# Shorter leads between the row maxima and the attention of the first and last head quads

## The diff under test

Before, the maxima of every quad are ready nine slots ahead of its attention, and the list of units begins 22 slots ahead of slot 0. Now a table gives the first two quads a gap of 7 and 8 slots, the last four 8, 7, 6 and 6; the others keep 9. The units begin 20 slots ahead of slot 0, and the first side work begins at slot -67 in place of -69, so that its distance to the first unit stays 47 slots. The windows of units grow or shrink by the difference of two gaps: 12 slots for the second and third quad, 14 for quads 28 to 30, 13 for the others. The load of the maxima stays four slots behind their transposition, three for a gap of 6. The side work of the second batch keeps its slots.

```diff
-    LEAD = 22
+
+    GAP = {0: 7, 1: 8, 28: 8, 29: 7, 30: 6, 31: 6}
+    LEAD = TT + GAP.get(0, 9)
+
+    def ready(q):
+        return TT * q - GAP.get(q, 9) if q >= 0 else -LEAD
+
     CH = 512
...
-        "mT": (-9, 4, 17, 30),
...
         if b == 0:
-            ahead_of_all(-69)
+            ahead_of_all(-67)
...
         for g in range(NQ):
-            m0 = SLOTS * b + WHEN["mT"][g]
+            m0 = ready(NQ * b + g)
             at(m0, "mT", b, g)
             at(m0, "msplit", b, g)
-            at(math.floor(m0) + 4, "mload", b, g)
+            at(m0 + min(4, GAP.get(NQ * b + g, 9) - 3), "mload", b, g)
...
     for q in range(B * NQ):
-        window = range(TT * q - LEAD, TT * (q + 1) - LEAD)
+        window = range(ready(q - 1), ready(q))
...
-            count = max(0, min(3, want, UQ - given), UQ - given - 3 * (TT - 1 - i))
-            if q < NQ:
+            count = max(0, min(3, want, UQ - given), UQ - given - 3 * (len(window) - 1 - i))
+            if q < NQ and len(window) == TT:
                 count = FIRST_CHUNKS[q][i]
-            elif q < NQ * (B - 1):
+            elif NQ <= q < NQ * (B - 1) and len(window) == TT:
                 count = CHUNKS[q % NQ][i]
```

## The computation

```python
B, S, D, H, HD, TK = 8, 256, 128, 16, 8, 1601
x = layernorm(x + self_attention(x))            # with relative positions
q, k, v = heads(x @ Wq.T), heads(ctx @ Wk.T), heads(ctx @ Wv.T)
attn = softmax(q @ k.T / sqrt(HD), axis=-1)     # (B, H, 256, 1601)
x = layernorm(x + merge(attn @ v) @ Wo.T)
x = layernorm(x + experts(x))                   # 8 experts, capacity 1.25 * B * S / 8
```

## Where the time went without the edit

| | |
|---|---|
| time, median of 3 runs | 1044.71 us (1042.21 to 1048.0) |
| the profiled execution | 1044.44 us, span 1042.7 us |
| TensorE matmul busy | 931.3 us (89%) |
| VectorE busy | 753.7 us (72%) |
| ScalarE busy | 672.3 us (64%) |
| GpSimd busy | 378.2 us (36%) |
| maxima: reductions of 128x512 (line 1069) | 768 of 687 ns, 504.9 us |
| exp of 128x512 (line 914) | 832 of 601 ns, 465.4 us |
| granted TensorE clock, mean | 0.96 |

### Its profile

One profiled execution on the slowest core, in us unless ns is written; L12 is line 12 of the kernel. 1 busy time (PEld: TensorE's weight loads), 2 busy tenths in 40 slices (PEclk: granted clock), 3 DMA queues, 4 the chain that ended last, 5 costly groups with the idle time before them and its releaser, 6 DMA issues. The chain is left out here.

```text
span 1042.7 us, 23922 instructions
## 1 busy us (share of the span) xinstructions
PE 931.3 (89%) x8674; PEld 544.2 (52%) x8674; DVE 753.7 (72%) x1949; ACT 672.3 (64%) x1372; POOL 378.2 (36%) x542
## 2 busy tenths in 40 slices
PE   5345589999999999999999999999999999997593
PEld 4233255556655665556555655565556444443373
DVE  7333587777888787878787888788878888872263
ACT  3334247777777877787777777777777676676120
POOL 5416234342454235423542254335322200210165
PEclk9878899999999999999999999999999999999697
DMA  6965771775076516751576147613751112021230
GB/s 184 270 203 168 228 232 47 222 222 171 25 224 199 188 39 189 224 189 51 160 246 192 55 144 242 212 54 118 232 173 43 56 47 80 7 82 36 61 102 18
DMA packets 125233, 146.98 MB, mean 141 GB/s; under 512 B 10971, under 2 KB 110916, under 8 KB 122812
## 3 DMA queue, kind: packets, MB, share of 16 engines
q1 hardware_dynamic: 121803, 140.46, 42.9%
q0 software_dynamic: 1920, 4.39, 1.2%
q10 hardware_dynamic: 1392, 0.60, 0.2%
HBM read 91.28 MB, written 53.95 MB: 139 GB/s over the span
## 5 line engine op out<-in xcount | busy, mean ns | idle before, releaser
L1069 DVE TENSOR_REDUCE mx<-bank 128x1 f32<-128x512 f32 x768 | 504.9, 687 | 136.7 <-PE bank L1279 133.3
L914 ACT ACTIVATE pr<-bank 128x512 f32<-128x512 f32 x832 | 465.4, 601 | 172.9 <-PE bank L1279 164.5
L1279 PE MATMUL bank<-ks_raw,qs 128*128 128x512 bf16 (+1 forms) x1024 | 312.1, 338 | 19.4 <-DVE mx L1069 12.3
L1279 PE MATMUL bank<-qs,ks_raw 128*128 128x256 bf16 x1664 | 308.2, 273 | 3.8 <-ACT pr L914 2.4
L574 POOL TENSOR_TENSOR zp<-zp,smx 128x512 f32<-128x512 f32 x116 | 120.5, 1039 | 295.5 <-DVE smx L1118 295.5
L1279 PE MATMUL bank<-pr,vb 128*9 128x256 f32 x3328 | 221.6, 380 | 0.1
L1279 PEld LDWEIGHTS bank<-qs,ks_raw 128*128 128x128 bf16 x1664 | 156.0, 98 | 100.4 <-ACT pr L914 18.6
L1279 PEld LDWEIGHTS bank<-ks_raw,qs 128*128 128x128 bf16 x1024 | 89.5, 98 | 148.4 <-DVE mx L1069 91.0
L1118 DVE CUSTOM_DVE_ANT_0 zp<-bank,bias_raw 128x256 f32<-128x256 f32 x240 | 91.1, 418 | 41.7 <-DMA bias_raw<-d_rel 36.0
L1279 PEld LDWEIGHTS bank<-pr,vb 128*9 128x9 f32 x3328 | 68.9, 89 | 95.3 <-issue 37.8
L976 ACT ACTIVATE pT<-bank 128x512 f32<-128x512 f32 x128 | 76.8, 600 | 48.4 <-PE bank L1339 48.3
(11 more groups left out here) (189 smaller groups left out, 914.4 us busy)
## 6 DMA issues: line engine op xcount, KB each, us to landing
bias_raw<-d_rel SPq DMA_DIRECT2D x64, 512.0 KB, 4.7
d_rel<-qe SPq DMA_DIRECT2D x120, 256.0 KB, 3.6
ks_raw<-d_k SPq DMA_DIRECT2D x96, 300.8 KB
d_k<-kp SPq DMA_DIRECT2D x24, 401.0 KB, 4.9
ctxs<-in_ctx_dram SPq DMA_DIRECT2D x8, 768.0 KB, 5.3
qs<-d_q SPq DMA_DIRECT2D x32, 144.0 KB
sq<-d_sq SPq DMA_DIRECT2D x29, 144.0 KB
sk<-d_sk SPq DMA_DIRECT2D x87, 48.0 KB
```

Of the source, the lines that this page charges most:

```text
L914: nc.scalar.activation(pr[:, n % NPR, :], b_sc[n % 3][:, :], ACT.Exp, scale=SCALE).then_inc(s_ex, 1)
L1069: nc.vector.tensor_reduce(mx4[:, h, st, c % NFC:c % NFC + 1], bank[:, 0:CH], AX, ALU.max).then_inc(s_mr, 1)
L1279: return nc.tensor.matmul(dst, lhsT, rhs, start=start, stop=stop, skip_group_check=shared)
```

## Expected

It took TensorE to have no room between attention's start and end, and to be nearer than VectorE to setting the pace by the tail; 1.2 + 1.3 = 2.5 us off 1044.7 gave 1042.2 us, between 1038 and 1047 us.

## On the chip

Run time went up by 0.73%.

| | before | after |
|---|---|---|
| time, median of four runs | 1044.31 us (1042.21 to 1048.0) | 1051.33 us (1050.7 to 1054.5) |
| ratio after / before | | 1.0073, 95% interval 1.0042 to 1.0104 |
| span of the profiled execution | 1042.7 us | 1049.1 us |

The changed kernel is slower by 0.7%, about 7 us; its profiled execution is 6.4 us longer. The page of after has these lines: busy time and share of each engine, and two of its rows of 40 slices.

The account below looks back on a forecast made before the run.

Parts of the forecast that it names:

- The tail: End of attention: three slots move into the stretch that has maxima; 1.2 us won, between 0.4 (TensorE paces) and 3.6 (VectorE paces).
- The front: Start of attention: beginning two slots earlier fills TensorE's idle time, up to 2.4 us; 1.3 us taken.
- The late load: Start of attention: maxima's rows load at slot -3, not -5, behind the bias load; takes part of the 2.4 us, leaving 1.3.
- The path to slower: Start of attention: load held behind the bias load reaches TensorE some 6 us late, tail wins nothing; 1048 us.
- the sum: Whole kernel: 1.2 us at the end plus 1.3 us at the start, 2.5 us off 1044.7 us.

## Review

### Why the prediction was wrong

It forecast 1042.2 us, 0.2% faster; the kernel went from 1044.3 to 1051.3 us, ratio 1.0073 (1.0042 to 1.0104).

**The main cause.** The row maxima of the first quad are loaded by three small DMAs that SyncE issues, and the first attention scores need them. The change moved them from slot -5 to slot -3 and so behind a load of the self attention's bias, in front of which SyncE waits for stores to land, 4.7 us here. The maxima were ready at 141.99 us and their load was issued at 146.24 us. With this load alone put back ahead of the bias load, the changed kernel took 1047.33 us, ratio 1.0029 (1.0013 to 1.0044) in place of 1.0073, and the stretch from the first maxima to the second quad's outputs 69.4 us in place of 72.2 (68.1 before the change). With this load alone made late in the kernel before, that kernel took 1049.51 us, ratio 1.0040 (1.0024 to 1.0056). So the timed runs put about 4 of the 7 us on this load, from both sides. The stretch, in single executions, gives it 2.8 us in the changed kernel.

**The tail was right.** The step said that three slots of attention move from the bare tail into a stretch where TensorE has little room, and took 1.2 us between 0.4 and 3.6. From the 25th quad's outputs to the end the time went from 228.6 to 227.8 us: 0.8 us. Over all traces that were taken it is 228.4 and 228.6 us with the old leads and 226.7 to 227.9 us with the new ones, on average about 1.2 us less.

**The front was the step that failed**, in sign. It said that two slots of attention would fill TensorE's idle time, worth up to 2.4 us and, less something for the late load, 1.3 us. In the traces the front, up to the second quad's outputs, lost 7.2 us (204.5 to 211.7 us). It is true that attention stands two slots earlier in the list, but the first scores ran 2.2 us later on the clock (150.75 against 148.57 us). The slot is a place in a list, not a time: what set the start was a transfer. The late load was seen, with its neighbour and its new place, and its price was booked as a discount on a gain instead of as a term of its own. The kernel before already waited 1.24 us for that load with its early issue, so nothing stood between a later issue and the start of attention. The path to slower that the prediction gave (the load held behind the bias load, some 6 us late at TensorE, 1048 us in all) had the right queue and the wrong sizes. It had the bias load land first, 4.7 us; but TensorE went on 4.5 us after the first of the three small loads was issued, and it stood for 1.53 us. The 4.7 us that were real stood in front of the bias load, for the stores. And the sum left out the units, of which more below.

The gain that the front was given had the wrong limit too. It was read from TensorE's idle time alone. The view by stretch of the kernel before, from the first maxima to the first scores, has VectorE busy for 11.98 of 12.17 us and TensorE for 8.59:

```profile
136.40:148.57 12.17, 8.59 (x62) 4.48 (x61) 11.98 (x34) 2.90 (x6) 4.91 (x10) 1.00 0.64 222
```

VectorE had hardly any room there, and a shorter lead takes no work from it. That this is why no gain is left fits what follows, but no run tested it by itself. With the load early and the units spread by hand the scores did start sooner, 9.2 us after the first maxima (145.51 against 136.3 us) in place of 12.2, and the stretch was still 69.0 us, not below the 68.1 of before.

**A step that was missing.** Nothing was said of how the units, the pieces of work that make a quad's maxima, are spread in the windows that became shorter. With a window of 12 slots the second quad loses its hand table and gets no unit in its first three slots. With a hand-made spread for it alone the kernel still took 1048.55 us, ratio 1.0059 (1.0036 to 1.0081), and TensorE's wait for the maxima's load grew to 2.57 us. With spread and early load together it took 1045.99 us, ratio 1.0004 (0.9987 to 1.0022), level with before. How much of the last 0.25% is the units' isn't settled, since the intervals overlap and the stretch itself shortened only from 69.4 to 69.0 us.

**What wasn't a cause.** The side work that moved along put a load of context rows ahead of the first store of q on SyncE. With the old order put back, the first unit started 4 us earlier (108.75 us), the first maxima were final at 139.2 us against 139.5, and the kernel took 1052.01 us, ratio 1.0076 (1.0047 to 1.0104). A bias load that lands at about 127 us in both takes the gain away.

**What stays open.** In the profiled executions 3.1 us of the loss lie ahead of the first maxima (136.4 to 139.5 us). But the changed kernel, the one with the early load, the one with the spread units and the one with both have the same list of work up to there, and their first maxima were final at 139.5, 137.8, 137.7 and 136.3 us. So most of those 3.1 us can be the spread between executions, and how much is the two slots of the second batch's side work that now come first wasn't separated. The third quad also lost its hand table, and no run gave it back, so its share isn't known. And with the load early and the second quad's units spread by hand, the two shorter leads in front bring nothing that can be measured.

### What to carry to other kernels

When a schedule is shifted, look at each in-order queue for pairs that change places, above all for a small load that falls behind an instruction that waits for something else. Price what stands behind such a wait as a term of its own, by the releaser's landing and not by the length of the wait seen so far. Before counting one engine's idle time as room, look at whether another engine is full in the same stretch. And look at which hand-made tables are chosen by a length or an index that the shift changes.

### What the runs showed of the hardware

TensorE's granted clock was at its lower level, 1.2 GHz, for a part of the stretch around the start of attention in the changed kernel (mean 0.94 in 139.5 to 168.3 us, against 1.00 before, which is 2.4 GHz throughout). TensorE had just stood for 1.53 us, and the first scores' pair took 0.61 us in place of 0.39. The Trainium skill, page "TensorE: Matmul & The Clock Gate", section "Wait — 56ns, not 53.3ns?", has 426.7 ns from start to start for 512 columns at the lower level and 215.7 ns at the upper. The starts in this case agree, as the next rows of TensorE's timeline show (after, then the kernel with the early load).

```profile
152.00 0.63 PE L1284 MATMUL bank<-ks_raw,qs 128*128 128x512 bf16 x1
152.42 0.63 PE L1284 MATMUL bank<-qs,ks_raw 128*128 128x256 bf16 x2
```

```profile
147.40 0.38 PE L1284 MATMUL bank<-qs,ks_raw 128*128 128x256 bf16 x2
147.61 0.60 PE L1344 MATMUL bank<-ident,zp 128*128 128x128 f32 x4
```

512 columns (one matmul of 512, or two of 256) take 0.42 us from start to start in the one and 0.21 in the other. It would be easy to blame the clock for the loss. But the kernel with early load and spread units had a mean of 0.93 between its first and second maxima, lower than the 0.94 of the changed kernel, and took 23.5 us there, as before the change. The kernel with the early load alone had 1.00 and took 26.1 us.

Unexpected was also how long TensorE can stand after a load's last issue. Before the change the last of the three small loads had been issued by 144.97 us (142.77 + 2.20) and TensorE could go on at 148.57 us, 3.6 us later; in the changed kernel it was 2.4 us (148.33 to 150.75), and 2.3 us in the kernel before with that load late (152.90 to 155.21). An issue 3.5 us later became a start 2.2 us later.
